# Two sets of attention scores masked by VectorE instead of TensorE, with banks and copies reordered around them

### What is the reference?

```python
def attn0(query):                        # Wq, Wk, Wv: 16 heads, 4 key-value heads
    scores = jnp.einsum('bhqd,bhkd->bhqk', rope(q), rope(k)) * SCALE
    attn = jax.nn.softmax(jnp.where(mask, -1e30, scores), axis=-1)
    out = jnp.einsum('bhqk,bhkd->bhqd', attn, v)
    h = out @ W1.T
    return (h * sigmoid(h)) @ W2.T
def attn1(x):                            # Wqkv: 16 heads each
    weights = jax.nn.softmax(jnp.where(allowed, scores / sqrt(16), -inf), axis=-1)
    return merge(jnp.einsum('bhqk,bhkd->bhqd', weights, v)) @ Wout
h = embed(x)
h = layernorm(h + attn0(h)); h = layernorm(h + ffn0(h))     # ffn0: ternary weights, relu squared
h = layernorm(h + attn1(h)); h = layernorm(h + moe(h))      # moe: shared expert plus one of 8
```

### What was edited?

In the third and fourth sets of each layer the mask products are left out and the scores are written with a fresh start. VectorE adds the mask while it moves the scores from PSUM into `soft`, two halves; then each half has its maximum and its subtraction within `soft`. TensorE's waits for banks 0 to 3 go by those adds. In `residual` and `down`, `projected` stands where `model` stood. In the third set ScalarE copies the first quarter of weights out between the two exponentials. The second layer's second half of output projections goes to banks 2 and 3 (before 6 and 7), its first piece ahead of the last head transposes, and the norm's back-transposes of the first half go to banks 4 and 5. The last slot's down-projection is made in two column halves with their own sums and statistics. The eight warm-up products go to four banks.

```diff
+        def projected(n, H):
+            return 2 if n == 2 and H else model(n, H)
         def third(H, m):
-            return 2 + m if H == 0 else (2, 6)[m]
+            return 4 + m if H == 0 else (2, 6)[m]
+        def masked_out(n):
+            return n % SETS >= 2
+        def masked_sets(n):
+            return sum(masked_out(i) for i in range(n))
+        def y_bank(part):
+            return 1 if part else 6
...
-                softmax_exp(n0 + 2)
-                weights_in(n0 + 2)
+                softmax_exp(n0 + 2, (0,))
+                weights_in(n0 + 2, (0,))
+                softmax_exp(n0 + 2, (1,))
+                weights_in(n0 + 2, (1, 2, 3))
...
             def scores_max(n):
                 dve.wait_ge(s_done, n + 1)
+                if masked_out(n):
+                    dve.wait_ge(ring_full, ring[("p", n - 2, 3)] + 1)
+                    causal = const("causal").unsqueeze(1).unsqueeze(1).to_broadcast([P, 2, 8, SEQ])
+                    done = 2 * masked_sets(n)
+                    for h in range(2):
+                        V.tensor_tensor(soft[:, n % 2, 16 * h:16 * h + 16, 0:SEQ].rearrange("p (g h) j -> p g h j", g=2),
+                                        ps[:, 2 * h:2 * h + 2, 0:8 * SEQ].rearrange("p g (h j) -> p g h j", j=SEQ),
+                                        causal, ALU.add).then_inc(s_masked, 1)
+                    for h in range(2):
+                        part = slice(16 * h, 16 * h + 16)
+                        x = soft[:, n % 2, part, 0:SEQ]
+                        dve.wait_ge(s_masked, done + h + 1)
+                        V.tensor_reduce(smax[:, part], x, AX.X, ALU.max).then_inc(s_max, 1)
+                        dve.wait_ge(s_max, done + h + 1)
+                        V.tensor_tensor(x, x, smax[:, part].unsqueeze(2).to_broadcast([P, 16, SEQ]),
+                                        ALU.subtract).then_inc(s_sub, 1)
+                    return
...
-                dve.wait_ge(y_done, s + 1)
-                V.tensor_tensor(y, bank(6)[:, 0:D], y, ALU.add).then_inc(y_sum, 1)
-                dve.wait_ge(y_sum, s + 1)
-                link(V.bn_stats(ystats, y))
-                link(V.bn_aggr(ymv[:, 2 * s:2 * s + 2], ystats))
+                n = halves(s)
+                w = D // n
+                for part in range(n):
+                    at = slice(part * w, (part + 1) * w)
+                    dve.wait_ge(y_done, s + part + 1)
+                    V.tensor_tensor(y[:, at], bank(y_bank(part))[:, 0:w], y[:, at], ALU.add).then_inc(y_sum, 1)
+                    dve.wait_ge(y_sum, s + part + 1)
+                    last = V.bn_stats(ystats[:, 6 * part:6 * part + 6], y[:, at])
+                link(last)
+                link(V.bn_aggr(ymv[:, 2 * s:2 * s + 2], ystats[:, 0:6 * n]))
...
-            keep_warm(8, 0)
+            for i in range(4):
+                keep_warm(2, i)
...
             def scores(n):
                 s = n % SETS
                 for g in range(4):
                     if n % SETS and g % 2 == 0:
-                        pe.wait_ge(s_sub, 2 * n - 1 + g // 2)
+                        if masked_out(n - 1):
+                            pe.wait_ge(s_masked, 2 * masked_sets(n - 1) + 1 + g // 2)
+                        else:
+                            pe.wait_ge(s_sub, 2 * n - 1 + g // 2)
+                    if masked_out(n):
+                        continue
                     mm(ps[:, g, 0:8 * SEQ], mask_bf[:, 0:P],
...
-                                          start=False, stop=(r == 1 and c == 1))
+                                          start=masked_out(n), stop=masked_out(n) or (r == 1 and c == 1))
...
-                pe.wait_ge(s_sub, 2 * SETS)
+                pe.wait_ge(s_masked, 2 * masked_sets(SETS))
...
-                pe.wait_ge(s_sub, 4 * SETS)
+                pe.wait_ge(s_masked, 2 * masked_sets(2 * SETS))
...
+            def second_half_out(s, m):
+                pe.wait_ge(ring_free, ring[("o", SETS + s)] + 1)
+                for k in range(DC):
+                    last = mm(ps[:, projected(2, 1) + m, (s - 2) * 4 * SEQ:(s - 1) * 4 * SEQ],
+                              wo_sb[:, k, m * P:(m + 1) * P], oT[:, k, s * 4 * SEQ:(s + 1) * 4 * SEQ],
+                              start=(k == 0), stop=(k == DC - 1))
+                if s == SETS - 1:
+                    last.then_inc(down_done, 1)
+            second_half_out(2, 0)
             heads(2 * SETS - 1)
-            for s in range(2, SETS):
-                ...
+            second_half_out(2, 1)
+            for m in range(DC):
+                second_half_out(3, m)
...
             def slot_down(s):
-                for k in range(IC):
-                    ...
+                n, w = IC // halves(s), D // halves(s)
+                for first in range(0, IC, n):
+                    pe.wait_ge(hmT_out, s + 1 + first // n)
+                    for part in range(halves(s)):
+                        into = bank(y_bank(part))
+                        for k in range(first, first + n):
+                            begin = DOWN0 + k * D + part * w
+                            ...
+                        if first + n == IC:
+                            last.then_inc(y_done, 1)
```

More of the change, by code:

```diff
@@ L196, in program @@
         eslot = sm(SLOTS)
-        ystats, ymv, yrstd = sm(6), sm(2 * SLOTS), sm(SLOTS)
+        ystats, ymv, yrstd = sm(12), sm(2 * SLOTS), sm(SLOTS)
         posi = sb("posi", [P, NT], I32)
@@ L232, in program @@
         s_exp = sem("s_exp")
+        s_masked, s_max = sem("s_masked"), sem("s_max")
         ring_full = sem("ring_full")
@@ L568, in v_in, with softmax_exp @@
                 last.then_inc(ring_free, 1)
-            def softmax_exp(n):
-                for h in range(2):
+            def softmax_exp(n, halves=(0, 1)):
+                for h in halves:
                     act.wait_ge(s_sub, 2 * n + h + 1)
@@ L574, in softmax_exp, with weights_in @@
                     nc.scalar.activation(x, x, ACT.Exp).then_inc(s_exp, 1)
-            def weights_in(n):
-                for r in range(4):
+            def weights_in(n, quarters=(0, 1, 2, 3)):
+                for r in quarters:
                     act.wait_ge(ring_full, ring[("p", n, r)] + 1)
@@ L926, in residual @@
                     s = 1.0 if scale is None else scale(m)
-                    V.scalar_tensor_tensor(xT[:, m, cols(H)], ps[:, model(n, H) + m, 0:HALF], s, hT[:, m, cols(H)],
+                    V.scalar_tensor_tensor(xT[:, m, cols(H)], ps[:, projected(n, H) + m, 0:HALF], s, hT[:, m, cols(H)],
                                            ALU.mult, ALU.add).then_inc(x_ready, 1)
@@ L1381, in down @@
                             wait(k)
-                        last = mm(ps[:, model(n, H) + m, 0:HALF], w[:, k, m * P:(m + 1) * P], src[:, k, cols(H)],
+                        last = mm(ps[:, projected(n, H) + m, 0:HALF], w[:, k, m * P:(m + 1) * P], src[:, k, cols(H)],
                                   start=(k == 0), stop=(k == depth - 1))
@@ L1555, in first_half_out @@
                 pe.wait_ge(ring_free, ring[("o", SETS + 1)] + 1)
-                pe.wait_ge(s_sub, 4 * SETS)
+                pe.wait_ge(s_masked, 2 * masked_sets(2 * SETS))
                 down(2, 0, wo_sb, oT, DC, lambda k: None)
             attention(1, qkv1_sb, 2, second_half_back, first_half_out, lambda: token_major(2, 0))
-            heads(2 * SETS - 1)
-            for s in range(2, SETS):
[L1562 to L1569, removed]
+            def second_half_out(s, m):
[7 more added lines that the diff above has]
+            second_half_out(2, 0)
+            heads(2 * SETS - 1)
+            second_half_out(2, 1)
+            for m in range(DC):
+                second_half_out(3, m)
             pe.wait_ge(xn_ready, 1)
@@ L1677, in slot_down @@
                     pe.wait_ge(y_sum, s)
-                for k in range(IC):
[L1679 to L1686, removed]
+                n, w = IC // halves(s), D // halves(s)
[5 more added lines that the diff above has]
+                            begin = DOWN0 + k * D + part * w
+                            mm(into[0:PART, 0:w], hmT[:, s % 2, k, 0:PART], ex[:, bass.ds(expert[s] * EW + begin, w)],
+                               start=(k == 0), stop=(k == IC - 1))
+                            last = mm(into[PART:SLOT, 0:w], hmT[:, s % 2, k, PART:SLOT],
+                                      ex[:, s * EW + begin:s * EW + begin + w], start=(k == 0), stop=(k == IC - 1))
+                        if first + n == IC:
+                            last.then_inc(y_done, 1)
             slot_tokens(0)
```

### Where does the old version spend its time?

The page is one execution under the profiler, slowest core; times in us unless marked ns, Lnnn a source line. Parts: engine busy times, 40 slices in busy tenths (PEclk is TensorE's granted clock), DMA queues, the critical chain, the costliest instruction groups (busy, mean ns, idle before and its releaser), DMA issues.

```text
span 257.5 us, 5810 instructions
## 1 busy us (share of the span) xinstructions
PE 243.7 (95%) x2348; PEld 173.8 (67%) x2348; DVE 156.4 (61%) x347; ACT 94.1 (37%) x208; POOL 62.8 (24%) x91
## 2 busy tenths in 40 slices
PE   8999999999999999999998999799999999999980
PEld 3776787888778868987656878788777344444440
DVE  0147877896694476677969764886833235444451
ACT  1151686434200859722648463013301122222230
POOL 8100000020001037651000000378350373222223
PEclk9999999999999999999999999999999999999998
DMA  7960000039900320009900000699127242000000
GB/s 232 377 272 0 3 5 3 1 103 420 424 36 0 130 117 0 0 8 351 408 3 3 5 4 0 250 403 237 27 79 208 70 109 43 15 14 11 18 15 13
DMA packets 10345, 28.45 MB, mean 110 GB/s; under 512 B 2300, under 2 KB 7552, under 8 KB 8656
## 3 DMA queue, kind: packets, MB, share of 16 engines
q1 hardware_dynamic: 8256, 24.48, 26.4%
q0 software_dynamic: 1056, 2.23, 3.2%
q10 hardware_dynamic: 1008, 1.38, 1.5%
HBM read 25.26 MB, written 3.28 MB: 111 GB/s over the span
## 4 chain that ended last, share of the span: by engine, by line
PE 74%; DVE 12%; ACT 5%; issue 4%; POOL 3%; POOLq 1%; DVEq 0%
PE ps L1655 11%; PE ps L1382 7%; PE ps L1581 6%; PE ps L1409 5%; PE ps L1682 4%; PE ps L1588 4%; PE ps L1234 4%; PE ps L1312 4%; PE ps L1200 4%; PE ps L1293 3%; PE ps L1281 2%; PE ps L1262 2%; PE ps L1326 2%; ACT late L582 2%; PE ps L1272 2%
## 5 line engine op out<-in xcount | busy, mean ns | idle before, releaser
L1655 PE MATMUL ps<-ex,soft 128*64 x64 | 30.2, 599 | 0.0
L1657 PE MATMUL ps<-ex,soft 128*64 128x512 f32 x64 | 30.2, 599 | 0.0
L1293 PE MATMUL ps<-cst,soft 128*128 128x128 f32 x128 | 17.6, 279 | 1.5 <-ACT ex L567 0.5
L1183 DVE SCALAR_TENSOR_TENSOR big<-big,ps 128x512 f32<-128x512 f32 (+1 forms) x9 | 5.6, 628 | 18.5 <-ACT big L739 18.5
L1581 PE MATMUL ps<-hT,sh 128*128 128x288 f32 x64 | 16.7, 412 | 0.1
L1293 PEld LDWEIGHTS ps<-cst,soft 128*128 128x128 f32 x128 | 13.7, 141 | 4.6 <-ACT late L582 2.6
L750 ACT ACTIVATE oT<-ps 128x512 f32<-128x512 f32 (+1 forms) x9 | 4.9, 550 | 31.9 <-PE ps L1671 31.7
L1655 PEld LDWEIGHTS ps<-ex,soft 128*64 128x64 f32 x64 | 8.1, 137 | 12.5 <-issue 11.6
L1312 PEld LDWEIGHTS ps<-ex,late 128*64 128x64 f32 x512 | 15.6, 138 | 1.4 <-issue 1.4
L1312 PE MATMUL ps<-ex,late 128*64 128x34 f32 x512 | 16.5, 225 | 0.0
L582 ACT ACTIVATE late<-ps 128x288 f32<-128x288 f32 x32 | 13.0, 410 | 9.2 <-PE ps L1293 8.7
(11 more groups left out here) (210 smaller groups left out, 543.2 us busy)
## 6 DMA issues: line engine op xcount, KB each, us to landing
ex<-in_experts SPq DMA_DIRECT2D x8, 1536.0 KB, 10.6
w_sb<-in_w SPq DMA_DIRECT2D x2, 1024.0 KB, 6.6
ex<-in_patches SPq DMA_DIRECT2D x6, 288.0 KB, 6.0
sh<-in_shared SPq DMA_DIRECT2D x1, 1536.0 KB, 6.5
slot_in<-late SPq DMA_DIRECT2D x8, 128.5 KB, 14.1
soft<-slot_in SPq DMA_DIRECT2D x8, 128.5 KB, 2.3
sh<-in_w_fc SPq DMA_DIRECT2D x1, 1024.0 KB, 6.7
ex<-in_w_proj SPq DMA_DIRECT2D x1, 1024.0 KB, 6.9
```

The lines of the kernel that those rows point to most:

```text
L1293: last = tr(into[:, j * P:(j + 1) * P], soft[:, n % 2, 2 * t:2 * t + 2, :].rearrange("p a b -> p (a b)"), ident)
L1655: mm(into[0:PART, :], xsT[:, s % 2, k, 0:PART], ex[:, bass.ds(expert[s] * EW + begin, INNER)], start=(k == 0), stop=(k == DC - 1))
L1657: last = mm(into[PART:SLOT, :], xsT[:, s % 2, k, PART:SLOT], ex[:, s * EW + begin:s * EW + begin + INNER], start=(k == 0), stop=(k == DC - 1))
```

### How fast was the old version?

| | us |
|---|---|
| median of 3 runs (lowest to highest) | 258.87 (258.82 to 259.61) |
| profiled execution | 259.35 |
| its span | 257.5 |
| TensorE busy in the span | 243.7 (95%) |
| TensorE weight loads | 173.8 (67%) |
| VectorE | 156.4 (61%) |
| ScalarE | 94.1 (37%) |
| GpSimd | 62.8 (24%) |
| chain that ended last: TensorE's share | 74% |
| VectorE, ScalarE, GpSimd shares of the chain | 12%, 5%, 3% |

### Faster or slower?

Run time stayed within half a per cent, down by 0.31%.

The changed kernel takes 258.63 us (median of 22 runs, 257.97 to 259.36), the kernel before 259.38 us in its 22 runs beside it (258.82 to 260.95). The ratio is 0.9969, with a 95% interval from 0.9956 to 0.9982: a gain of 0.75 us where 1.9 us was forecast. Ratios and intervals here come from all the runs of a session, so a ratio can differ a little from the quotient of two medians. Four of the 22 runs of the kernel before took 260.74 to 260.95 us and none of the changed kernel's did; without those four the medians lie 0.64 us apart.

What follows compares the result with a forecast made beforehand. The prediction took a relay of TensorE, VectorE and ScalarE to set the end where the change acts. Two layers' 1.5 us and the output projection's 0.4 us made 1.9 us off 258.87: 257.0 us, between 256.0 and 258.2.

Steps and rivals of the forecast that it cites:

- 0.75 us that was forecast for each layer: Softmax of the third and fourth sets: third quarter of transposes earlier by 0.6 to 0.9 us a layer, 1.5 us together.
- The step that failed: Third set's softmax: a copy fits between the exponentials; the third quarter waits for the second exponential, ending near 41.6.
- 0.6 us sooner: Third and fourth sets: without the four mask products, 0.65 us a set, the scores come 0.6 us sooner.
- The fourth set: Fourth set's scores: banks come free after VectorE's adds, so TensorE is there over a microsecond earlier.
- The output projection: Second layer: a quarter of 2.13 us of projections moves into TensorE's 1.15 us wait for the last normalization, gaining 0.4 us.
- The last projection split into two column halves: Last slot: the sums gain little, as GpSimd's reciprocal root follows its store of the slot before; nothing counted.
- The four warm-up banks: Warm-up at the kernel's start: no gain counted for its banks.
- The feared hold-up of the head transposes: Normalization queued behind VectorE's extra 1.4 us per set delays TensorE; two sets a layer lose 0.4 us more each: 260.2 us.

### Why was the prediction wrong?

The prediction was a gain of 1.9 us, to 257.0 us with a range from 256.0 to 258.2. The kernel took 258.63 us against 259.38, so the direction was right and the time lay above the range. The way that the prediction gave for the gain was wrong in one step, and two of its terms were too large.

**The main cause.** In the third and fourth sets of each layer TensorE no longer adds the causal mask, and VectorE adds it instead. The mask products left out bring the third set's scores 0.58 and 0.46 us sooner in the two layers. But VectorE now needs 4.33 us instead of 2.78 us for that set, and the way from the scores to the head transposes grew from 6.39 to 6.67 and 6.68 us. So 0.28 and 0.29 us of it went back, and 0.30 and 0.17 us were left of the 0.75 us that was forecast for each layer. With the mask left out altogether, so that VectorE has its shorter path and TensorE no mask products, that way took 6.10 and 6.25 us, and the kernel 257.56 us, 1.68 us under the kernel before in that session. At the residual that ends the second attention it was 1.68 us ahead of the kernel before, the changed kernel 0.68 us. Of the 1.00 us between them 0.79 us is VectorE's mask path, by the kernel that kept this path and only had ScalarE's copies behind both exponentials (0.89 us ahead); the other 0.21 us is the order of copy and exponential.

**The step that failed.** The prediction had VectorE's work nearly right, 4.2 us. It then said that ScalarE's copy of the first quarter of transposed weights fits between the two exponentials, and that the third quarter of transposes waits for the second exponential alone. But the copy needs transposed data. In the first layer the transposes began at 39.50 and the copy at 40.16, when VectorE's last subtraction had just ended (40.10) and the second exponential could have run. The exponential of 0.67 us and the copy of 0.41 us stood in series behind VectorE, and the third quarter needs both, the copy because the quarters go through two banks in turn and the third takes the first's bank. The exponential ended at 41.14 and the third quarter began at 41.29, another 0.15 us that the sum left out. That is 0.27 us earlier than before, once the earlier start of this execution (0.71 us) is taken off, and not 0.6 to 0.9 us. With the copy behind both exponentials the copy came last instead, the third quarter began at 41.13 and the kernel took 258.46 us, ratio 0.9969 as with the change: either way one stands behind the other, and the order is worth only 0.1 us a layer.

**The terms that were too large.** 0.6 us sooner was counted for the scores in both layers. In the second layer the third set's mask products had held only 0.49 us of the chain, and the scores came 0.46 us sooner. The other term is the output projection's, below.

**The fourth set.** The banks do come free after VectorE's adds, and TensorE had the first layer's fourth set of scores done at 39.13, as predicted over a microsecond sooner. Little of that was kept: TensorE then waited for the first exponential (0.37 us) and the second (0.73 us). The idle time before its transposes rose from 1.5 to 3.6 us over the kernel; with the mask left out or back on TensorE it was 1.5 us.

**The output projection.** 0.4 us was counted for moving a quarter of it into TensorE's wait; 0.21 us came, and 0.19 us in the kernel whose softmax was put back and whose projection was not. The later pieces now catch up with ScalarE's copy of the last heads and wait 0.22 us for it. Before, the copy ended at 164.29 while the first half of the 2.13 us of projections from 163.68 still ran, so it held nothing up.

**What held.** The last projection split into two column halves was counted as nothing. VectorE ends that slot's variance at 250.41 instead of 251.89, which is 0.13 us earlier beyond the 1.35 us by which the whole chain had moved; but GpSimd's reciprocal root still starts when its store of the slot before is done, at 250.72. The four warm-up banks were counted as nothing too: put alone into the kernel before they gave a ratio of 1.0003 (0.9981 to 1.0025). The feared hold-up of the head transposes by VectorE's normalizations did not occur: behind the third set they were released by ScalarE's copies, and the first layer's next ones came 8.82 us later in both kernels (52.24 after 43.42, 51.23 after 42.41). The 260.2 us named for that case does not come out of its terms either: four sets at 0.4 us on 258.87 give 260.47 us, or 260.07 with the projection's gain taken off.

**VectorE's rate.** An add, a maximum and a subtraction over 576 float32 elements took 0.75, 0.74 and 0.76 us each, the first out of PSUM and the others out of SBUF. So in this kernel a pass cost about the same wherever its data lay, and the added pass cost its whole time. The Trainium skill's page "VectorE: DVE Perf Modes" has `tensor_tensor` and `tensor_reduce` in float32 at their single rate from SBUF and PSUM alike (section on the perf-mode tier table); these rows agree. Its formula for a float32 add in SBUF, (N + 151) / 0.96 ns (section on the TRN2 errata), gives an estimate of 757 ns for 576 elements, against 0.76 us for the subtraction here.

### What carries over to other kernels?

Work taken from the busiest engine gains less than its time if the same chain then runs through an engine that takes longer over its replacement: add up the whole way from the producer to the next consumer, here 6.39 us before and 6.68 us after, before counting the removed 0.5 to 0.6 us as gain. Where a step waits for two results of one engine that works in order, as the third quarter of transposes did for ScalarE's copy and exponential, put both operations into the sum in series, and ask when the data of the one squeezed in between is there. And before reading a gain from two profiles, line them up on a mark near the start: here 0.71 us of the 1.35 us between the two chains was the start of one execution.

### What did the runs show that was not expected?

The start of the kernel comes in two groups: the second embedding's mark lay at 17.83 to 17.95 us in four of the traces and at 18.66 to 18.77 us in three, with the same warm-up spacing of 0.43 us. The early ones all had the warm-up in four banks, but one with four banks was late, and the times with and without showed no difference that could be measured. The groups part by TensorE's pace and not by the arrival of the weights: the embedding's first weight load starts at 4.33 to 4.45 us in the late traces and at 4.23 to 4.48 us in the early ones, but its matmuls between 4.5 and 6.5 us take 648 to 694 ns each in the late ones and 406 to 416 ns in the early ones, with a granted clock of 1.00 in both. Why the pace rises sooner in some executions stays open.
